# A gated depthwise-convolution block on eight cores: a new order of its steps, with the convolution done pair by pair

## The chip, the cores and the metric

The program runs on all 8 cores of one Trainium2 chip. Each core works on its own half image and exchanges nothing with the others. The metric is the device time of the slowest core in microseconds. Matmuls run on TensorE (PE; its weight loads are listed as PEld), elementwise work on VectorE (DVE), ScalarE (ACT) and GpSimd (POOL), and every transfer is issued by SyncE (SP, its queue SPq).

## The reference

For x of shape (4, 128, 128, 512) (batch, channels, rows, time), all in float32:

```python
y = x * rsqrt(mean(x**2, axis=1) + 1e-6) * g_norm      # over the 128 channels
ab = einsum('oc,bcft->boft', w_in, y) + b_in           # 128 -> 512 channels
a, b = ab[:, :256], ab[:, 256:]
y = a * sigmoid(b)                                     # 256 channels
y = depthwise 3x3 convolution(y, w_dw) + b_dw          # rows padded 1/1, time 2/0
y = silu(y)
out = einsum('co,boft->bcft', w_out, y) + b_out        # 256 -> 128 channels
return x + out
```

## The kernel before

Each core has one half image: 64 output rows of 512 points, with the 128 channels on the partitions. Rows are worked in pairs: 33 **fronts** (pairs of input rows, shifted up by one row, since an output pair needs a row above and one below; the first front has one row) and 32 output pairs. One front passes these stages:

- **Norm.** ACT squares x (L454), PE sums over the channels (L814), DVE scales the sums to a row of mean squares `ms_row` (L670), a small transfer spreads it over partitions (`gather_ms`, L232), POOL takes the power -0.5 (`inverse_rms`, L368). The result goes to device memory (`send_rinv`, L243) and is broadcast back to all partitions (`spread_rinv`, L254). POOL multiplies (`normalise`, L376), then the product is split into a high part (ACT, `xn_high`, L464) and a low part (POOL, `xn_low`, L383), because a product of two float32 values is made of three matmuls on split parts (low x high, high x high, high x low).
- **Input projection and gate.** Four units per front, one for each row and each half of the 256 channels. A unit is three matmuls into the bank `p_b` and three into a bank `p_a` (L803), a tanh and an affine step on ACT (L475, L478: together the sigmoid), and a multiply on DVE (`gate`, L688).
- **Convolution, first 128 channels.** The gated rows are moved between partitions (`move_y`, L267, four transfers) into `yb`, so that each group of 32 channels stands with its two rows and two time phases on 128 partitions. The result is split (ACT L486, POOL L391) and convolved by matmuls with block weights (`conv`, L857 and L861), for a **quad** of two pairs at once, in 4 groups of 32 channels. ACT applies the silu into `zb` (`silu_block`, L496), and `move_z` (L278, four transfers) moves it back into `z0`.
- **Convolution, second 128 channels.** One tap by ACT (`first_tap`, L508) and eight by DVE (`tap`, L704) into a PSUM tile, then silu (`silu_taps`, L517).
- **Output projection.** Both halves are split (`z1_high` L528, `z0_high` L537, and on POOL `z1_low` L400, `z0_low` L407), six matmuls per row are summed (`project_out`, L886), and DVE adds the bias and x (`add_residual`, L723). x is loaded a second time for this (`load_residual`, L291). The store follows (L297).

Every engine runs a list written out by hand, in order: loops over a step `k`, with semaphores between the engines. In step `k` of the main loop the input projection is at front `k-2`, the taps at pair `k-4`, the convolution by matmuls at a quad that begins at pair `k-6` or `k-7`, the output projection at pair `k-9`. Since `silu_block` of a quad writes the only buffer `zb`, it waits for the transfers of the quad before:

```python
act.wait_ge(blk_ready, n + 1)
if quad >= 1:
    act.wait_ge(z_moved, Z_MOVES * quad)
```

After the last front, the kernel has a written-out ending in which six output pairs and six convolution groups are left to PE.

## Time and profile before

| | us |
|---|---|
| median of 3 runs (587.9 to 595.43) | 592.18 |
| the profiled execution, its own time | 592.61 |
| span of its slowest core (core 1) | 590.7 |
| spans of the 8 cores | 581.3 to 590.7 |
| PE busy, share of the span | 88% |
| DVE | 85% |
| ACT | 75% |
| POOL | 73% |
| DMA queue 1, share of 16 engines | 69.5% |

The profile is one execution, on its slowest core. Busy time counts instructions from start to end, and neighbours overlap a little in their ends; so where the pace of a chain is wanted, the distance from one start to the next is the better number. The span and the execution's own time differ by 1.9 us, which lies around the program. No engine is busy all the time, so the waits between them decide, and they are read in order of time.

### The profile page before, as it was taken

To read this page: it belongs to the slowest core of one execution; us is meant where nothing else is said; L and a number is where in the kernel's file an instruction comes from. 1 tells how busy PE (TensorE), PEld (TensorE's weight loads), DVE (VectorE), ACT (ScalarE), POOL (GpSimd) and SP (SyncE) were. 2 spreads that over 40 slices of the span, in tenths; PEclk is the share of its full clock that TensorE was granted. 3 is DMA by queue.
4 is the path that set the end of the run, shared out by engine and by line. 5 is a ranking of instruction groups with operands and counts; after the bars stand their busy time and mean duration, and the time that the engine had idled before them with its cause. 6 is when DMAs were issued, how large, how long until landed. Compare 5 with 4: busy or idle time off the path is not lost.

```text
span 590.7 us, 7627 instructions; the slowest of 8 cores (581.3 to 590.7 us)
## 1 busy us (share of the span) xinstructions
PE 521.7 (88%) x2340; PEld 400.1 (68%) x2340; DVE 502.7 (85%) x561; ACT 445.6 (75%) x566; POOL 432.0 (73%) x201
## 2 busy tenths in 40 slices
PE   2475699699999999999999899998999899897995
PEld 0343466477877888777777677776767687675773
DVE  4567999897998889898989979898989999797754
ACT  3476789696969888888979699896979696884641
POOL 3326776796979869696979787897979789763830
PEclk9997899888888888888999989998999999997998
DMA  4446545859686877868686759879796968545854
GB/s 118 120 123 122 134 119 121 182 131 213 176 219 166 201 210 164 222 169 207 181 211 204 180 178 199 225 148 210 185 232 150 227 143 191 166 95 156 242 153 173
DMA packets 65722, 102.90 MB, mean 174 GB/s; under 512 B 15380, under 2 KB 48788, under 8 KB 65684
## 3 DMA queue, kind: packets, MB, share of 16 engines
q1 hardware_dynamic: 65684, 102.43, 69.5%
q8 instruction: 19, 0.31, 0.2%
q14 instruction: 19, 0.16, 0.1%
HBM read 51.28 MB, written 16.91 MB: 115 GB/s over the span
## 4 chain that ended last, share of the span: by engine, by line
PE 43%; DMA 16%; DVE 10%; issue 10%; SPq 9%; POOL 8%; ACT 4%; ACTq 0%; DVEq 0%; POOLq 0%
PE p_blk L857 14%; DMA z<-zb 9%; PE p_b L803 8%; PE p_o L886 7%; PE p_a L803 7%; DVE p_tap L704 6%; SPq L278 5%; PE p_blk L861 4%; DMA ms_sb<-ms_row 3%; DVE y L688 2%; SPq L267 2%; DMA yb<-y 2%; POOL rinv L368 2%; POOL yb_lo L391 2%; POOL xn_lo L383 2%
## 5 line engine op out<-in xcount | busy, mean ns | idle before, releaser
L704 DVE SCALAR_TENSOR_TENSOR p_tap<-y,wdw,p_tap 128x1024 f32<-128x1024 f32 (+1 forms) x202 | 247.4, 1229 | 2.4
L688 DVE SCALAR_TENSOR_TENSOR y<-p_a,bin_sb,sig 128x512 f32<-128x512 f32 x130 | 96.9, 746 | 50.5 <-issue 29.3
L475 ACT ACTIVATE sig<-p_b,bin_half 128x512 f32<-128x512 f32 x117 | 79.7, 682 | 35.4 <-PE p_b L803 34.1
L391 POOL TENSOR_TENSOR yb_lo<-yb,yb_hi 128x1024 fp32r<-128x1024 f32 x33 | 72.5, 2196 | 44.8 <-ACT yb_hi L486 44.8
L857 PE MATMUL p_blk<-yb_hi,block_lo 128*128 128x512 f32 x198 | 83.8, 423 | 24.1 <-ACT zb L496 23.9
L368 POOL TENSOR_TENSOR rinv<-ms_sb,neg_half 128x8 f32<-128x8 f32 x33 | 64.8, 1963 | 47.6 <-DMA ms_sb<-ms_row 47.6
L478 ACT ACTIVATE sig<-sig,half 128x512 f32<-128x512 f32 x130 | 94.2, 724 | 4.3
L376 POOL TENSOR_TENSOR xn<-xr,rinv_b 128x1024 f32<-128x1024 f32 x30 | 73.3, 2442 | 20.1 <-DMA rinv_b<-rinv_dram 19.9
L400 POOL TENSOR_TENSOR z_lo<-z,z_hi 128x1024 fp32r<-128x1024 f32 x30 | 73.1, 2437 | 18.3 <-ACT z_hi L528 18.3
L857 PE MATMUL p_blk<-yb_lo,block_hi 128*128 128x512 f32 x198 | 82.9, 419 | 0.0
L857 PE MATMUL p_blk<-yb_hi,block_hi 128*128 128x512 f32 x198 | 82.5, 416 | 0.0
L496 ACT ACTIVATE zb<-p_blk,bblk 128x512 f32<-128x512 f32 x61 | 41.2, 675 | 51.1 <-DMA z<-zb 49.2
L383 POOL TENSOR_TENSOR xn_lo<-xn,xn_hi 128x1024 fp32r<-128x1024 f32 x30 | 72.1, 2402 | 6.0 <-ACT xn_hi L464 6.0
L407 POOL TENSOR_TENSOR z_lo<-z,z_hi 128x1024 fp32r<-128x1024 f32 x28 | 68.1, 2431 | 4.8 <-ACT z_hi L537 4.8
L803 PE MATMUL p_b<-xn_hi,win_lo 128*128 128x512 f32 x117 | 53.5, 457 | 19.4 <-POOL xn_lo L383 8.8
L857 PEld LDWEIGHTS p_blk<-yb_hi,block_lo 128*128 128x128 f32 x198 | 40.2, 203 | 38.3 <-issue 29.4
L704 DVE SCALAR_TENSOR_TENSOR p_tap<-y,wdw,z 128x1024 f32<-128x1024 f32 (+1 forms) x42 | 63.8, 1539 | 0.7
L803 PE MATMUL p_a<-xn_hi,win_lo 128*128 128x512 f32 x130 | 55.4, 426 | 6.4 <-DVE y L688 6.3
L803 PE MATMUL p_a<-xn_hi,win_hi 128*128 128x512 f32 x130 | 53.8, 414 | 0.0
L803 PE MATMUL p_a<-xn_lo,win_hi 128*128 128x512 f32 x130 | 53.7, 413 | 0.0
L464 ACT ACTIVATE xn_hi<-xn 128x1024 fp32r<-128x1024 f32 (+1 forms) x33 | 34.2, 1036 | 22.2 <-DVE xn L655 13.8
L803 PEld LDWEIGHTS p_b<-xn_hi,win_lo 128*128 128x128 f32 x117 | 24.0, 205 | 38.6 <-issue 19.9
(125 smaller groups left out, 1093.0 us busy)
## 6 DMA issues: line engine op xcount, KB each, us to landing
xr<-x SPq DMA_DIRECT2D x35, 512.0 KB, 5.2
yb<-y SPq DMA_DIRECT2D x132, 128.0 KB, 4.2
rinv_b<-rinv_dram SPq DMA_DIRECT2D x32, 512.0 KB, 7.1
z<-zb SPq DMA_DIRECT2D x60, 256.0 KB, 4.7
res<-x SPq DMA_DIRECT2D x29, 512.0 KB, 8.8
out<-res SPq DMA_DIRECT2D x29, 512.0 KB, 5.4
y<-zb SPq DMA_DIRECT2D x4, 256.0 KB, 4.5
out<-xr SPq DMA_DIRECT2D x2, 512.0 KB, 2.7
```

The costliest lines, as they stand in the source:

```text
L368: nc.gpsimd.tensor_tensor(rinv[:, m % 2, :], ms_sb[:, m % 2, :], neg_half[:, :], ALU.pow).then_inc(rinv_ready, 1)
L376: nc.gpsimd.tensor_tensor(xn[:, :], xr[:, m % X_SLOTS, :], rinv_b[:, :], ALU.mult).then_inc(xn_ready, 1)
L383: nc.gpsimd.tensor_tensor(xn_lo[:, m % 2, :], xn[:, :], xn_hi[:, m % 2, :].bitcast(fp32), ALU.subtract).then_inc(xn_lo_ready, 1)
L391: nc.gpsimd.tensor_tensor(yb_lo[:, s, :, 1:1 + TB], yb[:, :, :], yb_hi[:, s, :, 1:1 + TB].bitcast(fp32), ALU.subtract).then_inc(yb_lo_read ...
L400: nc.gpsimd.tensor_tensor(low, z1_by_phase(m), high.bitcast(fp32), ALU.subtract).then_inc(z1_lo_ready, 1)
L407: nc.gpsimd.tensor_tensor(z0_lo[:, m % 2, :, :], z0_place(m // 2)[:, m % 2, :, :], z0_hi[:, m % 2, :, :].bitcast(fp32), ALU.subtract).then ...
L475: nc.scalar.activation(s, b_bank(n)[:, :], ACT.Tanh, bias=bin_half[:, HB + h:HB + h + 1], scale=0.5).then_inc(tanh_ready, 1)
L478: nc.scalar.activation(s, s, ACT.Identity, bias=half[:, 0:1], scale=0.5).then_inc(sig_ready, 1)
L688: nc.vector.scalar_tensor_tensor(out=y, in0=a, scalar=bin_sb[:, h:h + 1], in1=s, op0=ALU.add, op1=ALU.mult).then_inc(y_ready, 1)
L704: last = nc.vector.scalar_tensor_tensor(out=after[:, r:r + n, :], in0=y1[:, at:at + n, kw:kw + T], scalar=wdw[:, kh * KW + kw:kh * KW + kw ...
L803: ins = nc.tensor.matmul(psum, w, v, start=i == 0, stop=i == len(todo) - 1)
L857: last = nc.tensor.matmul(bank, w, v[:, s:s + 2, g, dj:dj + TB], start=start, stop=stop)
```

## The change

The change writes a new order of the same steps, with other buffers:

- The convolution is done per pair, not per quad. Its matmuls have 256 columns and not 512, and there are twice as many. `silu_block` works on 128x256, four times per step. `zb` has two buffers, one for even and one for odd pairs, so `silu_block` of pair m waits for the transfers of pair m-2.
- The lag is shorter. In step `s` the input projection is at front `s`, the taps and the convolution at pair `s-2`, the output projection at pair `s-3`. There are 36 steps, from 0 to 35, and no written-out ending.
- `z1` has two slots and not five, `z0_hi`, `z0_lo`, `z1_hi` and `z1_lo` one each. `z1_high` and `z0_high` therefore wait until the output projection of the pair before has ended.
- x stays in nine slots. The residual is added in place and stored from there; the second load of x is gone.
- `rinv_b`, `xsq` and `ms_row` have two buffers. Four fronts are normalised ahead (`FAST = 4`).
- `project_out` does the three matmuls of the tap half first and waits for the block half only after them. It uses one bank `p_o`, and a second one only for the last pair.
- The units of a front are ordered by channel half first (both rows of the first half, then both of the second), and `move_y` is split by row.

```diff
-X_SLOTS, RES_SLOTS, Y1_PAIRS, BLOCK_SLOTS, Z1_SLOTS, SIG_SLOTS = 3, 2, 3, 5, 5, 2
-FILLED = 6
-FIRST_OUT = 9
-FAST = 3
+X_SLOTS, Y1_SLOTS, BLOCK_SLOTS, SIG_SLOTS = 9, 4, 3, 3
+FAST = 4
...
-            def silu_block(quad, g):
-                if not valid(quad, PAIRS // 2):
-                    return
-                n = G * quad + g
+            def silu_block(m, g):
+                if not valid(m, PAIRS):
+                    return
+                n = G * m + g
                 act.wait_ge(blk_ready, n + 1)
-                if quad >= 1:
-                    act.wait_ge(z_moved, Z_MOVES * quad)
-                nc.scalar.activation(zb[:, g, :, :], conv_bank(n), ACT.Silu, bias=bblk[:, g:g + 1]
+                if m >= 2:
+                    act.wait_ge(z_moved, Z_MOVES * (m - 1))
+                else:
+                    act.wait_ge(blocks_ready, 2)
+                nc.scalar.activation(zb[:, m % 2, g, :], conv_bank(n), ACT.Silu, bias=bblk[:, g:g + 1]
                                      ).then_inc(zb_ready, 1)
...
+                todo = [(dp, dj, w, v) for dp in range(2) for dj in range(2)
+                        for w, v in ((block_lo, yb_hi), (block_hi, yb_hi), (block_hi, yb_lo))]
+                for i, (dp, dj, w, v) in enumerate(todo):
+                    last = nc.tensor.matmul(conv_bank(n), w[:, g, dp, dj, :],
+                                            v[:, (m + dp) % BLOCK_SLOTS, g, dj:dj + TB],
+                                            start=i == 0, stop=i == len(todo) - 1)
                 last.then_inc(blk_ready, 1)
...
+            for s in range(2, STEPS):
+                silu_taps(s - 3)
+                z1_high(s - 3)
+                sigmoid(s, 0)
+                silu_block(s - 2, 0)
+                z0_high(s - 3)
+                sigmoid(s, 1)
+                xn_high(s + 1)
+                silu_block(s - 2, 1)
+                sigmoid(s, 2)
+                silu_block(s - 2, 2)
+                square(s + 3)
+                sigmoid(s, 3)
+                block_high(s)
+                silu_block(s - 2, 3)
+                first_tap(s - 1)
...
+            for s in range(2, STEPS + 1):
+                add_residual(s - 4, 1)
+                if s > 2:
+                    mean_squares(s + 2)
+                tap(s - 2, 0)
+                gate(s, 0)
+                tap(s - 2, 1)
+                tap(s - 2, 2)
+                gate(s, 1)
+                tap(s - 2, 3)
+                gate(s, 2)
+                tap(s - 2, 4)
+                tap(s - 2, 5)
+                add_residual(s - 3, 0)
+                tap(s - 2, 6)
+                gate(s, 3)
+                tap(s - 2, 7)
...
+            for s in range(2, STEPS):
+                project_in(s, 0)
+                conv(s - 2, 0)
+                project_in(s, 1)
+                conv(s - 2, 1)
+                project_in(s, 2)
+                conv(s - 2, 2)
+                project_out(s - 3, 0)
+                project_in(s, 3)
+                conv(s - 2, 3)
+                project_out(s - 3, 1)
+                sum_squares(s + 3)
```

Three places of the order bear on the argument. The first is POOL, one step of the middle of the program. `z_lo` with `z1_hi_ready` is `z1_low`, with `z0_hi_ready` it is `z0_low`. Before:

```order
L376 TENSOR_TENSOR xn<-xr,rinv_b 128x1024 [waits xn_lo_ready,rinv_in]
L368 TENSOR_TENSOR rinv<-ms_sb,neg_half 128x8 [waits rinv_out0,ms_moved0]
L400 TENSOR_TENSOR z_lo<-z,z_hi 128x1024 [waits z1_hi_ready]
L391 TENSOR_TENSOR yb_lo<-yb,yb_hi 128x4x256 [waits yb_hi_ready]
L383 TENSOR_TENSOR xn_lo<-xn,xn_hi 128x1024 [waits xn_hi_ready]
L407 TENSOR_TENSOR z_lo<-z,z_hi 128x1024 [waits z0_hi_ready]
```

And now:

```order
L340 TENSOR_TENSOR xn<-xr,rinv_b 128x1024 [waits xn_lo_ready,rinv_in1]
L363 TENSOR_TENSOR z_lo<-z,z_hi 128x1024 [waits z1_hi_ready]
L370 TENSOR_TENSOR z_lo<-z,z_hi 128x1024 [waits z0_hi_ready]
L332 TENSOR_TENSOR rinv<-ms_sb,neg_half 128x8 [waits rinv_out0,ms_moved0]
L347 TENSOR_TENSOR xn_lo<-xn,xn_hi 128x1024 [waits xn_hi_ready]
L355 TENSOR_TENSOR yb_lo<-yb,yb_hi 128x4x256 [waits yb_hi_ready]
```

The six instructions are the same. `rinv` has moved behind both `z_lo`, and `yb_lo` to the end of the step.

The second place is SP, the same step. `ms_sb` is `gather_ms`, `rinv_dram` is `send_rinv`, `rinv_b` is `spread_rinv`, `yb` is `move_y`, `z` is `move_z`. Before, a step with the transfers of a quad:

```order
L278 DMA z<-zb 128x2x256 [waits z0_lo_ready,zb_ready]
L278 DMA z<-zb 128x2x256 x3
L297 DMA out<-res 128x1024 [waits o_ready]
L243 DMA rinv_dram<-rinv 128x8 [waits xn_ready,rinv_ready]
L222 DMA xr<-x 128x1024 [waits xn_ready]
L254 DMA rinv_b<-rinv_dram 128x1024 [waits xn_ready,rinv_out1]
L291 DMA res<-x 128x1024 [waits stored1]
L267 DMA yb<-y 32x4x256 [waits yb_lo_ready,y_ready]
L267 DMA yb<-y 32x4x256 x3
L232 DMA ms_sb<-ms_row 128x1x8 [waits rinv_ready,ms_read]
```

And now:

```order
L220 DMA ms_sb<-ms_row 128x1x8 [waits rinv_ready,ms_read]
L272 DMA out<-xr 128x1024 [waits o_ready]
L211 DMA xr<-x 128x1024 [waits stored0,stored1]
L256 DMA yb<-y 32x4x256 [waits yb_lo_ready,y_ready]
L256 DMA yb<-y 32x4x256
L230 DMA rinv_dram<-rinv 128x8 [waits rinv_in1,rinv_ready]
L256 DMA yb<-y 32x4x256 [waits yb_lo_ready,y_ready]
L256 DMA yb<-y 32x4x256
L240 DMA rinv_b<-rinv_dram 128x1024 [waits xn_ready,rinv_out1]
L265 DMA z<-zb 128x1x256 [waits z0_lo_ready,zb_ready]
L265 DMA z<-zb 128x1x256 x3
```

The second load of x is gone. The transfers of `y` stand on both sides of `send_rinv`, and those of `z` are in every step, with half the bytes.

The third place is ACT, from the silu of the taps to the second sigmoid. Before, the silu of the taps stands two thirds into a step's work and `z1_high` half a step behind it:

```order
L496 ACTIVATE zb<-p_blk,bblk 128x512 [waits z_moved,blk_ready]
L517 ACTIVATE z1<-z1,bdw_sb 128x1024 [waits tap_done]
L475 ACTIVATE sig<-p_b,bin_half 128x512 [waits y_ready,b_ready]
L478 ACTIVATE sig<-sig,half 128x512 [waits tanh_ready]
L454 ACTIVATE xsq<-xr 128x1024 [waits ms_ready,x_loaded1]
L528 ACTIVATE z1_hi<-z1 128x1024 [waits p_o_ready,z1_ready]
L475 ACTIVATE sig<-p_b,bin_half 128x512 [waits y_ready,b_ready]
```

And now:

```order
L470 ACTIVATE z1<-z1,bdw_sb 128x1024 [waits tap_done]
L479 ACTIVATE z1_hi<-z1 128x1024 [waits p_o_ready,z1_ready]
L427 ACTIVATE sig<-p_b,bin_half 128x512 [waits y_ready,b_ready]
L430 ACTIVATE sig<-sig,half 128x512 [waits tanh_ready]
L450 ACTIVATE zb<-p_blk,bblk 128x256 [waits z_moved,blk_ready]
L487 ACTIVATE z0_hi<-z0 128x1024 [waits p_o_ready,z_moved]
L427 ACTIVATE sig<-p_b,bin_half 128x512 [waits y_ready,b_ready]
```

Both now stand ahead of the first sigmoid of a step, and the silu waits for the tap that ended DVE's step just before it.

## Rows read from the trace of the kernel before

**Rows 1.** The page's busy times, with their share of the span.

```profile
PE 521.7 (88%) x2340; PEld 400.1 (68%) x2340; DVE 502.7 (85%) x561; ACT 445.6 (75%) x566; POOL 432.0 (73%) x201
```

**Rows 2.** Waits over the whole span: engine, line, releaser: us in total, times, longest.

```profile
ACT zb L496 <- DMA z<-zb: 49.2, 15, 5.3
PE p_blk L857 <- ACT zb L496: 23.9, 11, 4.2
```

**Rows 3.** One line's instructions: ns min/median/max, first and last start.

```profile
L383 POOL TENSOR_TENSOR xn_lo<-xn,xn_hi x30: 2349/2404/2430, 52.6 to 520.6; 128x1024 fp32r<-128x1024 f32 x30
...
L803 PE MATMUL p_a<-xn_lo,win_hi x130: 387/397/632, 22.1 to 544.4; 128*128 128x512 f32 x130
...
L368 POOL TENSOR_TENSOR rinv<-ms_sb,neg_half x33: 1635/1713/2642, 10.9 to 496.2; 128x8 f32<-128x8 f32 x33
```

**Rows 4.** PE in order of time, full clock: start, us, instruction.

```profile
308.99 0.39 PE L857 MATMUL p_blk<-yb_lo,block_hi 128*128 128x512 f32 x1
309.22 0.41 PE L861 MATMUL p_blk<-yb_hi,block_lo 128*128 128x256 f32 x2
309.46 0.41 PE L861 MATMUL p_blk<-yb_hi,block_hi 128*128 128x256 f32 x2
```

**Rows 5.** Window 200 to 220 us: busy of each engine, granted clock, DMA.

```profile
200.00:220.00 20.00, 20.00 (x96) 16.52 (x95) 17.14 (x19) 17.00 (x23) 14.59 (x7) 0.81 0.76 190
```

**Rows 6.** PE in order of time, in that stretch.

```profile
211.29 0.43 PE L857 MATMUL p_blk<-yb_hi,block_hi 128*128 128x512 f32 x1
211.55 0.43 PE L857 MATMUL p_blk<-yb_lo,block_hi 128*128 128x512 f32 x1
```

**Rows 7.** POOL in order of time.

```profile
319.95 2.44 POOL L400 TENSOR_TENSOR z_lo<-z,z_hi 128x1024 fp32r<-128x1024 f32 x1
322.35 2.21 POOL L391 TENSOR_TENSOR yb_lo<-yb,yb_hi 128x1024 fp32r<-128x1024 f32 x1
324.51 2.42 POOL L383 TENSOR_TENSOR xn_lo<-xn,xn_hi 128x1024 fp32r<-128x1024 f32 x1
```

**Rows 8.** ACT in order of time; in brackets the idle time before.

```profile
306.90 0.69 ACT L496 ACTIVATE zb<-p_blk,bblk 128x512 f32<-128x512 f32 x1 [2.88 <-DMA z<-zb]
307.49 1.05 ACT L486 ACTIVATE yb_hi<-yb 128x1024 fp32r<-128x1024 f32 x1
...
314.80 1.14 ACT L517 ACTIVATE z<-z,bdw_sb 128x1024 f32<-128x1024 f32 x1
315.85 0.67 ACT L475 ACTIVATE sig<-p_b,bin_half 128x512 f32<-128x512 f32 x1
316.55 0.72 ACT L478 ACTIVATE sig<-sig,half 128x512 f32<-128x512 f32 x1
...
318.13 1.12 ACT L528 ACTIVATE z_hi<-z 128x1024 fp32r<-128x1024 f32 x1
```

**Rows 9.** DVE in order of time.

```profile
525.40 2.60 DVE L704 SCALAR_TENSOR_TENSOR p_tap<-y,wdw,p_tap 128x1024 f32<-128x1024 f32 x2
527.91 0.75 DVE L688 SCALAR_TENSOR_TENSOR y<-p_a,bin_sb,sig 128x512 f32<-128x512 f32 x1
528.57 1.27 DVE L704 SCALAR_TENSOR_TENSOR z<-y,wdw,p_tap 128x1024 f32<-128x1024 f32 x1
```

**Rows 10.** SP's queue in order of time: issues.

```profile
311.69 2.52 SPq L267 DMA_DIRECT2D yb<-y  x4
...
320.01 0.33 SPq L243 DMA_DIRECT2D rinv_dram<-rinv  x1
320.38 0.43 SPq L222 DMA_DIRECT2D xr<-x  x1
```

**Rows 11.** Transfers issued from 311 to 314 us: KB each, median us to landing.

```profile
yb<-y SPq DMA_DIRECT2D x4, 128.0 KB, 4.0
```

**Rows 12.** The same, from 326 to 329 us.

```profile
yb<-y SPq DMA_DIRECT2D x4, 128.0 KB, 3.2
```

**Rows 13.** The same, from 298 to 302.4 us.

```profile
z<-zb SPq DMA_DIRECT2D x4, 256.0 KB, 4.7
```

More of the change, by code:

```diff
@@ L281, in load_residual, with move_z @@
+            def move_z(m):
                 if not valid(m, PAIRS):
                     return
-                place, loaded, _ = residual(m)
-                if residual_place(m) is not None:
-                    sp.wait_ge(xn_ready, FRONTS)
-                elif m < RES_SLOTS:
-                    sp.wait_ge(wout_ready, 1)
-                    sp.wait_ge(built, 8)
-                else:
-                    sp.wait_ge(stored[m % RES_SLOTS], 16 * (m // RES_SLOTS))
-                sp.dma_start(place, x[:, ROWS * m:ROWS * (m + 1), :]).then_inc(loaded, 16)
+                sp.wait_ge(zb_ready, G * (m + 1))
+                if m >= 2:
+                    sp.wait_ge(z0_lo_ready, m - 1)
+                for q in range(ROWS * PH):
+                    sp.dma_start(z0[:, m % 2, q, :], zb[q * Q:(q + 1) * Q, m % 2, :, :]).then_inc(z_moved, 16)
@@ L546, in _ @@
-            nc.scalar.activation(xsq[:, 0:T], xr[:, 0, 0:T], ACT.Square)
+            act.wait_ge(half_ready, 1)
+            nc.scalar.activation(sig[:, 0, 0:1], half[:, 0:1], ACT.Silu).then_inc(warm, 1)
+            act.wait_ge(warm, 1)
             for m in range(FAST):
                 square(m)
-            act.wait_ge(half_ready, 1)
             xn_high(0)
             blocks_high(0)
-            sigmoid(0, 1, 0)
+            sigmoid(0, 0)
             xn_high(1)
-            square(3)
-            sigmoid(0, 1, 1)
+            sigmoid(0, 1)
@@ L556, in _ @@
             xn_high(2)
-            for k in range(FAST, FILLED):
-                sigmoid(k - 2, 0, 0)
-                sigmoid(k - 2, 0, 1)
-                square(k + 1)
-                if k > FAST:
-                    xn_high(k - 1)
-                block_high(k - 3)
-                sigmoid(k - 2, 1, 0)
-                first_tap(k - 3)
-                sigmoid(k - 2, 1, 1)
-                if k == FAST + 1:
-                    blocks_high(1)
-                silu_taps(k - 5)
-            for k in range(FILLED, STEPS):
-                quad, g = (k - 6) // 2, 2 * (k % 2)
-                sigmoid(k - 2, 0, 0)
-                square(k + 1)
-                z1_high(k - 8)
-                sigmoid(k - 2, 0, 1)
-                silu_block(quad, g)
-                block_high(k - 3)
-                xn_high(k - 1)
-                sigmoid(k - 2, 1, 0)
-                z0_high(k - 8)
-                first_tap(k - 3)
-                sigmoid(k - 2, 1, 1)
-                silu_block(quad, g + 1)
-                silu_taps(k - 5)
@@ L602, in _ @@
-            z1_high(E - 1)
-            z0_high(E - 2)
-            z0_high(E - 1)
+            square(4)
+            sigmoid(1, 0)
+            sigmoid(1, 1)
+            blocks_high(1)
+            block_high(0)
+            sigmoid(1, 2)
+            first_tap(0)
+            block_high(1)
+            sigmoid(1, 3)
+            for s in range(2, STEPS):
[14 more added lines that the diff above has]
+                first_tap(s - 1)
@@ L718, in add_residual @@
                     return
[L719 to L725 removed]
+                n = ROWS * m + r
@@ L733, in _ @@
             build_blocks(1, 0, 0)
+            normalise(0)
             build_blocks(1, 0, 1)
-            normalise(0)
-            mean_squares(2)
             xn_low(0)
+            normalise(1)
+            xn_low(1)
+            gate(0, 0)
+            normalise(2)
+            gate(0, 1)
+            xn_low(2)
+            build_blocks(0, 1, 0)
+            build_blocks(0, 1, 1)
+            gate(1, 0)
             build_blocks(1, 1, 0)
+            gate(1, 1)
             build_blocks(1, 1, 1)
-            normalise(1)
@@ L785, in _ @@
-            for i in range(len(TAPS)):
-                tap(E - 1, i)
-                if i < 1 + ROWS:
-                    add_residual(*((E - 7, 1), (E - 6, 0), (E - 6, 1))[i])
-                if i == 5:
-                    dve.wait_ge(z0_lo_ready, E - 4)
-                    z0_low(E - 4)
-            for m in range(E - 5, E):
-                for r in range(ROWS):
-                    add_residual(m, r)
-                if m + 2 < E:
-                    z0_low(m + 2)
+            gate(1, 2)
```

575 lines of the change are left out of this document (222 added, 353 removed).

## The prediction

> **What bounds the kernel now.** I read the busy times first [rows 1]: PE 88% and DVE 85% of 590.7 us. Neither is full, so I went to the waits [rows 2]. The longest is ACT at `silu_block`, 49.2 us in 15 waits, for the transfers z<-zb; PE waits 23.9 us behind it for the bank that this silu frees. The reader should see one of them in [rows 8]: at 306.90 ACT has idled 2.88 us, and `yb_hi` starts only after it. It comes once per quad, and a quad is two steps.
>
> The pace comes from [rows 3]. Front 3 can be projected when its `xn_lo` ends, at 52.6 + 2.4 = 55.0 us; the last input projection ends at about 544.6. That is 489.6 us for 30 fronts, **16.3 us per step**. The rest, 590.7 - 544.6 = 46.1 us, is the ending.
>
> **The step after, by busy time.** PE: 36 matmuls of 512 columns at 0.23 us from start to start (308.99 to 309.22) and 48 of 256. A 256-column pair takes 0.24 (309.22 to 309.46), so each costs 0.12 [rows 4]; 36 x 0.233 + 48 x 0.12 = 14.2, with the sums over the channels under 15 us. Cutting the convolution into pairs thus costs PE 48 x 0.12 - 24 x 0.233 = 0.2 us per step, hidden by PE's idle time. If PE runs at a granted clock of 0.81, as from 200 to 220 us [rows 5], 512 columns take 0.26 [rows 6] and the step 16.8 us: then the cover is gone. That 0.81 lies between the clock's two levels of 1.2 and 2.4 GHz, nearer the upper. DVE: eight taps at 2.51 / 2, six short operations at 0.66 [rows 9], the mean square: 14.5 us. ACT gains two short silus per step: 256 columns cost between half of 0.59 and all of it (306.90 to 307.49 for 512 [rows 8]); I take 0.4, so 4 x 0.4 - 2 x 0.59 = +0.4 us, which its idle time covers as long as ACT is not the link of a chain. The load of x that disappears was never waited for long; I cost it at nothing, except that it leaves the queue shorter.
>
> **The wait that goes.** With two buffers of `zb`, the silu waits for the transfers of two pairs before, a whole step old. The 49.2 us on ACT vanish. That alone would give at most 49.2 / 31 = 1.6 us per step, so 14.7, about PE's own time. What is late next decides, and the shorter lag closes three loops, each with one turn per step.
>
> *Loop 1, taps.* The silu of the taps waits for DVE's last tap, and the first gate waits behind it: silu 1.14, `z1_high` 1.05, tanh 0.70, affine 0.72 [rows 8], handovers 0.3 (an estimate at 0.05 to 0.1 each: 315.85 + 0.67 to 316.55 is 0.03, and the wait for another engine is a little longer), then on DVE four gates and one residual at 0.66 and seven taps, 2.51 + 1.2 + 2.51 + 1.2 + 1.27 [rows 9]. 3.9 + 12.0 = 15.9; the third sigmoid comes about 0.2 late: **16.1 us**. Before, silu and tap had most of a step between them.
>
> *Loop 2, POOL.* `rinv` now stands behind `normalise`, `z1_low` and `z0_low`, and `move_y` of the second row stands behind `send_rinv`, so it leaves late. `block_high` waits for its landing, `block_low` for that, and the next `normalise` stands behind. 3 x 2.4 (319.95 to 322.35 [rows 7]; the three are of one size) + `rinv` 1.7 (its median [rows 3]) + send 0.37 (320.01 to 320.38) + first issue 2.52 / 4 = 0.63 [rows 10] + landing of the second + `yb_hi` 1.05 [rows 8] + `yb_lo` 2.2 [rows 7] + handovers 0.2 = 13.35 + landing. For the landing the rows give 4.0 with other transfers ahead [rows 11] and 3.2 without [rows 12]. After, only the few bytes of `rinv` go just ahead, so I take 3.4, near the quiet end: **16.8 us**, with ends 16.55 and 17.35. `xn_lo` fits into the landing.
>
> *Loop 3, z.* Last silu of a pair, three issues of z at 0.63 and the landing of the fourth, `z0_high` 1.05, `z0_low` 2.4, `rinv` 1.7, send 0.37, issue 0.63, landing of y, `yb_hi` 1.05, short silu 0.5, handovers 0.2. That is 9.8 + the two landings. Half the bytes of [rows 13] should land faster than its 4.7; it is the size of y, so again 3.4: 16.6 us. With 4.7 and 4.0 it is 18.5, with 3.2 twice 16.2.
>
> The Trainium skill (DMA: Bandwidth & Descriptors, "Anatomy of one DMA") puts one transfer at 2.0 us plus bytes over 436 GB/s, 2.3 us for 128 KB, measured on another issuing path. The rows, at 3.2 and 4.0, do not agree; by it, loop 2 would be 15.7 and loop 3 14.4, and the tap loop would decide.
>
> The step is the longest loop: **16.8 us**, against 16.3. Each step loses 0.5, though the largest wait is gone: it is turned into landings inside loops 2 and 3.
>
> **The ending.** From the end of the last input projection, 12 us into its step (two thirds of ACT's sigmoids and PE's four units lie before it): last silu of pair 30 at +3; z issues and landing 5.3; `z0_high` 1.05 and `z0_low` 2.4: +12; `project_out` of one row 1.4, since it stands ahead of the last convolution group, that group 1.45, silu 0.5: +15.4; z again 5.3, split 3.5: +24.2; the block half of one row and a full second row 2.1, residual 0.75, store and landing about 2.5: **29.7 us**, with 27 and 34 as ends. Before: 46.1. The six pairs left over are now two, so 16.4 us are gained.
>
> **The beginning.** Front 3 starts its step at 56.5 instead of 55.0: four fronts normalised ahead save about 4 us, but the first convolution (48 x 0.12 = 5.8 us) now stands ahead of it on PE. Ends: 52 and 60.
>
> **Sum.** Span = 56.5 + 29 T + 12 + 29.7; with the 1.9 us around it, 100.1 + 29 T. T = 16.8 gives **587 us**, against 592.6 of the profiled execution; the median, 592.2, is as good as the same. One tenth of T is 2.9 us, and that is why the rivals differ in T alone.
>
> **Rivals.**
>
> *Landings short (faster).* The second load of x is gone, transfers land at or under 3.2, `rinv` at its minimum of 1.64: T between 16.1 and 16.5, where the tap loop ends it. 100.1 + 29 x 16.3 = **573 us**. For it: [rows 12] lie in a running step. Against: all three loops must hit their low ends. The skill's rule above is this rival; there it would be 29 x 16.1 + 100.1 = 567. Chance 0.25.
>
> *The z and y landings pace the step (slower).* The place is loop 3: if the two landings reach 8.2 together (4.2 for z, behind the broadcast of `rinv`, and 4.0 for y), T is 18.0 and the time **622 us**. It decides from 7.2 together, where T is 17.0 and the time 593. For it: z was at 4.7 [rows 13], y at 4.0 in every second step, and every engine stands in one circle, so each disturbance is paid in full. Against: half the bytes, a shorter queue. Chance 0.2.
>
> *PE paces the step (slower).* The trace shows the 256-column matmuls only two by two with the same weights. A weight load takes 400.1 / 2340 = 0.17 us [rows 1]; if each new one had to end before its matmul, 48 x 0.17 instead of 48 x 0.12 would make PE's step 17.3. A stretch at 0.81 does the same to a part of the steps. T 17.5: **608 us**. Against: in [rows 4] a pair costs 0.24 although each half has a load of its own. Chance 0.1. The Trainium skill (TensorE: Matmul & The Clock Gate, "Back-to-back issue gap") says that the spacing is set by load and matmul together; with its 0.107 for each, in sequence, 48 matmuls would take 10.2 us. The rows' 0.12 speaks against a plain sum.
>
> *Forecast*, T from 16.5 to 17.3, 578 to 602 us: chance 0.45.
>
> **Numbers.** 587 us. A measurement of this kernel tells about 2% from no change, so faster is under 580 (T under 16.6): the first rival and a fifth of the forecast, 0.34. Slower is over 604 (T over 17.4): most of the two slow rivals, 0.25. Within: 0.41. The range 566 to 618 leaves out the slow end of the z loop (up to 18.5, 637 us) and little else.
>
> **What would show it.** The waits of ACT `zb` for z are gone. The distance of two `normalise` on POOL is 16.8. POOL waits for ACT `yb_hi` about 2 us in each step, ACT waits for the y transfers ahead of `yb_hi`, and SP stands at `send_rinv` before it may issue the second y. Pairs of 256-column matmuls stand 0.24 apart. The last store comes about 30 us after the last input projection. It is wrong if ACT waits at `z0_high` for several us per step (loop 3), if the first gate alone is late (loop 1), or if PE is busy throughout.

## The result, and the profile after

The changed kernel takes **623.86 us** (median of 4 runs, 620.3 to 625.78), the kernel before, timed beside it, 592.36 us (587.9 to 595.43). The ratio is **1.0531, with a 95% interval from 1.0448 to 1.0614**: slower. The forecast was 587 us, with a range from 566 to 618. It was wrong: the measured time lies above the range.

The page of the changed kernel (span 622.0 us on core 7; the eight cores lie between 614.7 and 622.0): busy times, and the chain that ended last by engine and by line.

```profile
PE 519.7 (84%) x2964; PEld 413.3 (66%) x2964; DVE 512.9 (82%) x554; ACT 462.4 (74%) x627; POOL 455.9 (73%) x204
...
POOL 61%; issue 27%; DVE 5%; DMA 2%; ACT 2%; PE 2%; SPq 1%; POOLq 0%; ACTq 0%; DVEq 0%
POOL xn L340 14%; POOL z_lo L370 11%; POOL xn_lo L347 11%; POOL yb_lo L355 11%; POOL rinv L332 8%; POOL z_lo L363 6%; DVE p_tap L625 3%; POOL block_lo L375 1%; DMA xr<-x 1%; DVE y L610 1%; SPq L280 1%; DVE z L625 1%; DMA yb<-y 1%; DMA z<-zb
```

Against [rows 1], in a span that is 31 us longer, PE is busy 2 us less, DVE 10 more, ACT 17 more and POOL 24 more, with three more instructions. The chain stands on POOL for 61% of the span, though POOL is busy for only 73%. An engine that is idle for a quarter of the time and still carries the chain may be part of a circle: it waits for something that waited for it. The waits, longest first in total (us, times, longest), name the partners; whether they close a circle is tested below. On the engines:

```profile
POOL yb_lo L355 <- ACT yb_hi L438: 126.0, 33, 18.8
DVE y L610 <- ACT sig L430: 57.3, 44, 8.3
ACT yb_hi L438 <- DMA yb<-y: 54.8, 29, 4.7
...
PE p_blk L735 <- POOL yb_lo L355: 39.8, 30, 8.3
...
ACT z_hi L487 <- DMA z<-zb: 7.9, 12, 2.5
```

and on SP's queue:

```profile
SPq L230 <- POOL rinv L332: 138.8, 32, 6.2
```

The two rows of [rows 2] have gone or shrunk: ACT no longer waits for z at `silu_block`, and PE waits 8.5 us for `zb`. In their place POOL waits for `yb_hi`, `yb_hi` for the y transfers, SP for `rinv`, once per step each. One step of POOL, in order of time (start, duration, in brackets the idle time before):

```profile
298.90 2.17 POOL L355 TENSOR_TENSOR yb_lo<-yb,yb_hi 128x1024 fp32r<-128x1024 f32 x1 [3.98 <-ACT yb_hi L438]
301.04 3.36 POOL L340 TENSOR_TENSOR xn<-xr,rinv_b 128x1024 f32<-128x1024 f32 x1
304.36 2.44 POOL L363 TENSOR_TENSOR z_lo<-z,z_hi 128x1024 fp32r<-128x1024 f32 x1
306.77 2.40 POOL L370 TENSOR_TENSOR z_lo<-z,z_hi 128x1024 fp32r<-128x1024 f32 x1
309.13 1.63 POOL L332 TENSOR_TENSOR rinv<-ms_sb,neg_half 128x8 f32<-128x8 f32 x1
310.73 2.41 POOL L347 TENSOR_TENSOR xn_lo<-xn,xn_hi 128x1024 fp32r<-128x1024 f32 x1
316.45 2.18 POOL L355 TENSOR_TENSOR yb_lo<-yb,yb_hi 128x1024 fp32r<-128x1024 f32 x1 [3.31 <-ACT yb_hi L438]
318.60 2.83 POOL L340 TENSOR_TENSOR xn<-xr,rinv_b 128x1024 f32<-128x1024 f32 x1
```

The link between the last two waits lies on SP's queue and on ACT, same step:

```profile
310.79 0.33 SPq L230 DMA_DIRECT2D rinv_dram<-rinv  x1
311.24 1.18 SPq L256 DMA_DIRECT2D yb<-y  x2
```

```profile
315.31 1.06 ACT L438 ACTIVATE yb_hi<-yb 128x1024 fp32r<-128x1024 f32 x1 [1.75 <-DMA yb<-y]
```

Read as one turn: `normalise` to `z1_low` 3.32, `z1_low` 2.41, `z0_low` 2.36, `rinv` 1.60, to the first y issue 0.51, that issue 0.59, landing of the second 3.48 (311.83 to 315.31), `yb_hi` with its handover 1.14, `yb_lo` 2.15. Sum **17.56 us**. This is loop 2 of the forecast, link by link, 0.8 longer than its 16.8.

**Where the 31 us are.** Each span splits at the first and the last start of `xn_lo`, as in [rows 3]. For the changed kernel that row is

```profile
L347 POOL TENSOR_TENSOR xn_lo<-xn,xn_hi x30: 2392/2408/2434, 64.1 to 571.0; 128x1024 fp32r<-128x1024 f32 x30
```

The table does the same for all kernels that were run; the step is the distance of the two starts over 29. The median counts every execution, while the ratio leaves out the few in which the cores of one die got a lower granted clock and ran longer (one of 4 for e1, two of 11 for f3, one of 6 for g1). It is taken against the kernel before as timed beside that run, whose medians lie between 590.75 and 592.57, so it need not be the quotient of two medians of this table.

| kernel | first `xn_lo` | step | rest after the last | span | median | ratio to before, 95% |
|---|---|---|---|---|---|---|
| before | 52.6 | 16.14 | 70.1 | 590.7 | 592.36 | |
| changed | 64.1 | 17.48 | 51.0 | 622.0 | 623.86 | 1.0531 (1.0448 to 1.0614) |
| second y ahead of `send_rinv` (e1) | 65.8 | 16.50 | 50.6 | 594.8 | 598.55 | 1.0139 (1.0104 to 1.0173) |
| `rinv` ahead of both `z_lo` (e2) | 66.5 | 16.33 | 50.9 | 591.0 | 591.29 | 1.0017 (0.9996 to 1.0039) |
| x of front 4 earlier (e3) | 59.7 | 17.43 | 51.0 | 616.2 | 617.30 | 1.0465 (1.0438 to 1.0492) |
| first tap not from SBUF (e4) | 63.8 | 16.60 | 51.8 | 596.9 | 599.24 | 1.0164 (1.0135 to 1.0194) |
| one more `pow` ahead of `rinv` (d1) | 65.5 | 19.01 | 49.4 | 666.1 | 666.12 | 1.1255 (1.1205 to 1.1306) |
| one more `pow` ahead of `yb_lo` (d2) | 65.9 | 17.40 | 49.1 | 619.6 | 622.11 | 1.0505 (1.0459 to 1.0551) |
| one `zb` buffer (f4) | 66.3 | 17.41 | 49.9 | 621.0 | 623.50 | 1.0500 (1.0433 to 1.0568) |
| e1, tap silu late (f1) | 65.5 | 16.48 | 49.0 | 592.4 | 595.00 | 1.0033 (0.9998 to 1.0068) |
| e2, e3, tap silu late (f2) | 60.1 | 16.53 | 49.0 | 588.5 | 590.85 | 0.9962 (0.9931 to 0.9993) |
| f2, output projection later (f3) | 59.8 | 16.47 | 50.4 | 587.9 | 589.71 | 0.9966 (0.9942 to 0.9991) |
| f3, convolution in two banks (g1) | 59.7 | 16.22 | 50.5 | 580.6 | 582.62 | 0.9836 (0.9793 to 0.9879) |

Changed against before: beginning +11.5, 29 steps x 1.34 = +38.9, rest -19.1: +31.3 us. The rest after the last `xn_lo` is shorter by 19.1, where the forecast's terms gave 26.0 (70.1 less 2.4 + 12 + 29.7); the step loses twice those 19.1. The pace before was 16.14, not the 16.3 of the forecast, whose 489.6 / 30 ends at the last input projection, 21.6 us behind its `xn_lo`.

### The profile page after: what moved, and what is told of

It reads as the page before. It is cut to its first block, busy times and chain, and to the rows that moved or that the text cites. A ratio compares the mean times of both kernels' runs of the same rounds, so it can differ in the third digit from the quotient of the medians.

```text
span 622.0 us, 9042 instructions; the slowest of 8 cores (614.7 to 622.0 us)
## 1 busy us (share of the span) xinstructions
PE 519.7 (84%) x2964; PEld 413.3 (66%) x2964; DVE 512.9 (82%) x554; ACT 462.4 (74%) x627; POOL 455.9 (73%) x204
## 4 chain that ended last, share of the span: by engine, by line
POOL 61%; issue 27%; DVE 5%; DMA 2%; ACT 2%; PE 2%; SPq 1%; POOLq 0%; ACTq 0%; DVEq 0%
POOL xn L340 14%; POOL z_lo L370 11%; POOL xn_lo L347 11%; POOL yb_lo L355 11%; POOL rinv L332 8%; POOL z_lo L363 6%; DVE p_tap L625 3%; POOL block_lo L375 1%; DMA xr<-x 1%; DVE y L610 1%; SPq L280 1%; DVE z L625 1%; DMA yb<-y 1%; DMA z<-zb 1%; PE p_blk L735 0%
## 5 line engine op out<-in xcount | busy, mean ns | idle before, releaser
L735 PE MATMUL p_blk<-yb_hi,block_lo 128*128 128x256 f32 x500 | 147.5, 295 | 48.3 <-POOL yb_lo L355 39.8
L355 POOL TENSOR_TENSOR yb_lo<-yb,yb_hi 128x1024 fp32r<-128x1024 f32 x33 | 72.1, 2185 | 126.0 <-ACT yb_hi L438 126.0
L735 PEld LDWEIGHTS p_blk<-yb_hi,block_lo 128*128 128x128 f32 x500 | 95.8, 192 | 75.6 <-POOL yb_lo L355 44.9
L735 PE MATMUL p_blk<-yb_hi,block_hi 128*128 128x256 f32 x500 | 142.6, 285 | 0.0
L735 PE MATMUL p_blk<-yb_lo,block_hi 128*128 128x256 f32 x500 | 142.4, 285 | 0.0
L427 ACT ACTIVATE sig<-p_b,bin_half 128x512 f32<-128x512 f32 x125 | 85.1, 681 | 24.6 <-PE p_b L691 24.5
L735 PEld LDWEIGHTS p_blk<-yb_hi,block_hi 128*128 128x128 f32 x500 | 95.8, 192 | 3.0
L735 PEld LDWEIGHTS p_blk<-yb_lo,block_hi 128*128 128x128 f32 x500 | 96.1, 192 | 0.0
L340 POOL TENSOR_TENSOR xn<-xr,rinv_b 128x1024 f32<-128x1024 f32 x30 | 94.5, 3150 | 0.0
L363 POOL TENSOR_TENSOR z_lo<-z,z_hi 128x1024 fp32r<-128x1024 f32 x32 | 83.4, 2606 | 11.8 <-ACT z_hi L479 11.8
L438 ACT ACTIVATE yb_hi<-yb 128x1024 fp32r<-128x1024 f32 x33 | 35.0, 1061 | 54.8 <-DMA yb<-y 54.8
L450 ACT ACTIVATE zb<-p_blk,bblk 128x256 f32<-128x256 f32 x125 | 57.8, 462 | 19.8 <-PE p_blk L735 19.7
L638 DVE SCALAR_TENSOR_TENSOR xr<-p_o,bout_sb,xr 128x512 f32<-128x512 f32 x62 | 46.3, 746 | 8.6 <-PE p_o L758 8.6
```

The costliest lines, as they stand in the source:

```text
L340: nc.gpsimd.tensor_tensor(xn[:, :], front(m), rinv_b[:, m % 2, :], ALU.mult).then_inc(xn_ready, 1)
L355: nc.gpsimd.tensor_tensor(yb_lo[:, s, :, 1:1 + TB], yb[:, :, :], yb_hi[:, s, :, 1:1 + TB].bitcast(fp32), ALU.subtract).then_inc(yb_lo_read ...
L363: nc.gpsimd.tensor_tensor(z1_lo[:, :, :, :], by_phase(m), z1_hi[:, :, :, :].bitcast(fp32), ALU.subtract).then_inc(z1_lo_ready, 1)
L427: nc.scalar.activation(s, b_bank(n)[:, :], ACT.Tanh, bias=bin_half[:, HB + h:HB + h + 1], scale=0.5).then_inc(tanh_ready, 1)
L735: last = nc.tensor.matmul(conv_bank(n), w[:, g, dp, dj, :], v[:, (m + dp) % BLOCK_SLOTS, g, dj:dj + TB], start=i == 0, stop=i == len(todo) ...
```

## The experiments

**Is the place of `rinv` and of the second y the step's length?** The first two kernels undo one part each of the order that closes the circle. `e1` issues both rows of y ahead of `send_rinv`:

```diff
                 move_y(s, 0)
+                move_y(s, 1)
                 if s + 2 >= FAST:
                     send_rinv(s + 2)
-                move_y(s, 1)
```

> Only SP's order changes: in each step the two y transfers of the second row are issued ahead of send_rinv, not behind it. Theory A (the step is the POOL loop through rinv, send_rinv, the late y transfers, yb_hi, yb_lo): the second row's gate ends at about 7.8 us into a step and rinv at 10.7, so the transfers leave about 3 us earlier, POOL's wait for yb_hi (126 us in all) falls to under a third, and the tap loop at about 16.3 us takes over from 17.5: 29 x 1.2 = 34 us less, about 590. Rival B (POOL, at 14 us of work, and DMA landings pace it anyway, or the z transfers do): the wait reappears at z0_high or at the broadcast of rinv, and the time stays at 615 to 625. Rival C (the tap loop and ACT's order pace it): no change either, with ACT then idle ahead of the silu of the taps.

Measured 598.55 us, step 16.50 against 17.48. The direction is that of theory A, the sizes are not: about 590 us was expected, and POOL's wait for `yb_hi` falls from 126.0 only to 84.5 us, not under a third. A new wait stands at the place where the tap loop would show, ACT's silu waiting for DVE's last tap, with 27.0 / 32 = 0.84 us per turn:

```profile
ACT z L470 <- DVE z L625: 27.0, 32, 1.8
```

`e2` leaves SP alone and puts `rinv` ahead of both `z_lo`:

```diff
                 normalise(s + 1)
+                inverse_rms(s + 2)
                 z1_low(s - 3)
                 z0_low(s - 3)
-                inverse_rms(s + 2)
```

> Only POOL's order changes: inverse_rms stands directly behind normalise, ahead of z1_low and z0_low. Theory A: rinv and send_rinv are out of the way of the second y transfers, which then leave on their gate; the loop through rinv is cut. But z0_low ends 1.6 us later, and PE needs it for the output projection that stands ahead of the fourth unit. So about 16.5 to 17.0 us per step, 592 to 610. Rival B and C as for the first run: 615 to 625.

Measured 591.29 us, just under the bottom of what was expected, step 16.33. So one order of six POOL instructions is worth 32 us. DVE now has no idle time left; the window from 200 to 300 us (us, busy and count of PE, PEld, DVE, ACT, POOL, granted clock, share and GB/s of DMA):

```profile
200.00:300.00 100.00, 95.17 (x561) 76.53 (x562) 99.06 (x95) 85.08 (x117) 83.90 (x38) 1.00 0.59 159
```

That is 16.2 us of DVE's work in a step of 16.33, where the forecast had 14.5. The difference is one instruction, the first tap, which takes 3.07 us here and not 1.28 (why is shown below with `e4`): 14.5 + 1.8 = 16.3. In `e1` DVE is busy for 98.2 us of the same window. So what is next after loop 2 is DVE's own work, lengthened, as much as any circle through it. The new order has a price elsewhere, too: `z0_low` starts 9.6 us after `yb_lo` and not 7.9, and the output projection now waits for it, for 28.1 us in all against 4.3 in the changed kernel.

```profile
ACT sig L427 <- PE p_b L691: 44.2, 33, 2.2
...
PEld p_o L758 <- POOL z_lo L370: 28.1, 29, 2.4
```

**Is it POOL's path, or POOL's load?** Two kernels add the same instruction, a `pow` on a 128x8 scratch tile, once per step. `d1` has it ahead of `rinv`, where it would be in the circle, `d2` between `xn_lo` and `yb_lo`, in the time in which y is in flight.

```diff
                 z0_low(s - 3)
+                pool.wait_ge(padded, s - 2)
+                nc.gpsimd.tensor_tensor(scratch[:, :], unit_in[:, :], neg_half[:, :], ALU.pow).then_inc(padded, 1)
                 inverse_rms(s + 2)
```

```diff
                 xn_low(s + 1)
+                pool.wait_ge(padded, s - 2)
+                nc.gpsimd.tensor_tensor(scratch[:, :], unit_in[:, :], neg_half[:, :], ALU.pow).then_inc(padded, 1)
                 block_low(s)
```

> The changed kernel with one more POOL instruction per step, a power on a 128x8 tile like rinv (1.6 us), on a tile that nothing reads, placed directly ahead of rinv. Theory A (a loop through rinv, send_rinv, the second y transfers, yb_hi and yb_lo sets the step): all of it shows, 30 x 1.6 = 48 us, about 670. Rival B (POOL or its total work is no bound, something else paces): under 15 us.

> The same extra POOL instruction, placed behind xn_lo and ahead of yb_lo, where POOL waits 3.3 us for yb_hi. Theory A: it hides in that wait, 622 to 627. Rival (POOL's total work sets the step): the same 48 us as in the run before, about 670.

The same 1.64 us of work, by place. `d1`, POOL in order of time:

```profile
301.12 2.17 POOL L358 TENSOR_TENSOR yb_lo<-yb,yb_hi 128x1024 fp32r<-128x1024 f32 x1 [3.00 <-ACT yb_hi L443]
...
311.39 1.63 POOL L399 TENSOR_TENSOR scratch<-unit_in,neg_half 128x8 f32<-128x8 f32 x1
312.99 1.63 POOL L335 TENSOR_TENSOR rinv<-ms_sb,neg_half 128x8 f32<-128x8 f32 x1
...
320.00 2.18 POOL L358 TENSOR_TENSOR yb_lo<-yb,yb_hi 128x1024 fp32r<-128x1024 f32 x1 [3.02 <-ACT yb_hi L443]
```

and the wait ahead of `yb_lo` in `d2`:

```profile
POOL yb_lo L358 <- ACT yb_hi L443: 75.7, 33, 19.7
```

In `d1` the idle time is still 3.0 and the step 1.53 longer (19.01): 666.12 us, +42. In `d2` the wait falls from 126.0 to 75.7, by 50 us of the 54 that the 33 instructions take, and the time stays (622.11). So work inside loop 2 is paid nearly in full, the same work outside it is not, and taking work out of it helps (e1, e2): loop 2 is the bound of the changed kernel, and POOL's busy time is not.

**Why 17.5 and not 16.8?** The two durations that don't fit the forecast are `normalise` and the first tap. Both in the groups by line and form (count | us in total, mean ns | idle before), changed kernel:

```profile
L340 POOL TENSOR_TENSOR xn<-xr,rinv_b 128x1024 f32<-128x1024 f32 x30 | 94.5, 3150 | 0.0
...
L363 POOL TENSOR_TENSOR z_lo<-z,z_hi 128x1024 fp32r<-128x1024 f32 x32 | 83.4, 2606 | 11.8 <-ACT z_hi L479 11.8
```

```profile
L625 DVE SCALAR_TENSOR_TENSOR p_tap<-y,wdw,p_tap 128x1024 f32<-128x1024 f32 x184 | 236.3, 1284 | 2.4
L625 DVE SCALAR_TENSOR_TENSOR p_tap<-y,wdw,z 128x1024 f32<-128x1024 f32 x24 | 46.8, 1949 | 6.2 <-ACT z L461 5.8
```

Taps that add to `p_tap`, in PSUM, take 1.28. The first tap reads y and `z`, both in SBUF, and takes 1.95. In order of time, DVE:

```profile
300.26 1.90 DVE L625 SCALAR_TENSOR_TENSOR p_tap<-y,wdw,z 128x1024 f32<-128x1024 f32 x1 [1.37 <-ACT z L461]
...
318.00 3.99 DVE L625 SCALAR_TENSOR_TENSOR p_tap<-y,wdw,z 128x512 f32<-128x512 f32 x2 [0.58 <-ACT z L461]
```

Beside the POOL rows above: POOL's `yb_lo` runs until 301.07; the tap, issued at 300.26, ends 1.09 after that, at 302.16; `normalise`, issued at 301.04, ends at 304.40, 2.24 after the tap. Each instruction ends a little less than its undisturbed duration after the other engine's: 1.09 against 1.28, 2.24 against 2.4. At 318.00 the tap comes in two halves, shown as one row of 3.99. They run beside `yb_lo` (to 318.63) and `normalise` (to 321.43) and end at 321.99, as they would if they took turns with them; the row does not show the halves apart. The rows agree with the Trainium skill (SBUF — State Buffer, "Who interferes with whom"): a DVE instruction with two inputs in SBUF contends with a GpSimd one that reads SBUF, and the order of issue decides which of the two is blocked.

`e4` lets the first tap read `p_tap` and leaves the rest alone; `p_tap` is set to zero once at the start, and ACT's tap is left out of the sum.

```diff
+            nc.vector.memset(p_tap[:, :, :], 0.0)
...
-                before, after = z if i == 0 else p_tap, z if i == len(TAPS) - 1 else p_tap
+                before, after = p_tap, z if i == len(TAPS) - 1 else p_tap
```

> The first DVE tap of each pair reads the PSUM tile p_tap instead of z1 in SBUF, so that only one of its two tensor operands lies in SBUF; the value of ACT's tap is left out of the sum. Everything else, waits and counts included, is as in the changed kernel. Theory F (normalise on POOL takes 3.36 us and not 2.4 because it runs beside this tap, which itself takes 1.9 and not 1.28, and normalise lies in the POOL loop): both fall to 2.4 and 1.28, the step by about 0.9 us, 29 x 0.9 = 26 us, to about 598. Rival G (normalise is slow because of the transfers that run beside it, or it does not lie in the loop): normalise stays at 3.3, or it falls and the time stays within 5 us of 624.

Measured 599.24 us, step 16.60. The first of these rows is `normalise` now:

```profile
L340 POOL TENSOR_TENSOR xn<-xr,rinv_b 128x1024 f32<-128x1024 f32 x30 | 71.7, 2391 | 2.0 <-DMA rinv_b<-rinv_dram 2.0
...
L626 DVE SCALAR_TENSOR_TENSOR p_tap<-y,wdw,p_tap 128x1024 f32<-128x1024 f32 x208 | 266.9, 1283 | 3.3 <-ACT z L461 0.9
```

`normalise` loses 0.76 and `z1_low` 0.15 (2606 to 2456); the step loses 0.88. The two mean losses on POOL are the whole gain. POOL's wait for `yb_hi` is as long as before (126.6 us against 126.0), so loop 2 is still the bound. With the operands apart it has the length that was forecast for it, 16.8, less 0.2.

**Is the second buffer of `zb` worth anything?** `f4` takes it back, and with it the wait for the transfers of the pair just before returns.

```diff
-                if m >= 2:
-                    act.wait_ge(z_moved, Z_MOVES * (m - 1))
+                if m >= 1:
+                    act.wait_ge(z_moved, Z_MOVES * m)
...
-                nc.scalar.activation(zb[:, m % 2, g, :], conv_bank(n), ACT.Silu, bias=bblk[:, g:g + 1]
+                nc.scalar.activation(zb[:, 0, g, :], conv_bank(n), ACT.Silu, bias=bblk[:, g:g + 1]
```

> The changed kernel with a single zb buffer again: silu_block of pair m waits for the z transfers of pair m-1. Theory H (the two buffers are worth little here, since z0_high stands directly behind silu_block and waits for the same transfers, which land within 0.2 us of silu_block's turn): 622 to 630. Rival (the second buffer is what removed the 49 us of waits before): with 31 waits of 1 to 3 us, 650 or more.

Measured 623.50 us, the same. The wait is there and small:

```profile
ACT zb L450 <- DMA z<-zb: 9.3, 15, 1.2
```

So the second buffer did not take the 49.2 us of [rows 2] away: in the new order 9.3 come back without it. What did is open. The transfer per pair, with half the bytes, and the new places of `silu_block` are left, and neither was undone by itself.

**The beginning.** In the changed kernel ACT waits 7.80 us for x of front 4, whose load stands on SP's queue behind `spread_rinv(3)`:

```profile
38.19 1.06 ACT L407 ACTIVATE xsq<-xr 128x1024 f32<-128x1024 f32 x1 [7.80 <-DMA xr<-x]
```

`e3` moves that one line.

```diff
             spread_rinv(1)
+            load(4)
             send_rinv(2)
...
             spread_rinv(3)
-            load(4)
```

> Only the beginning changes: the load of front 4 is issued after the second broadcast (about 16 us) and not after the fourth (31 us). Theory D (the 10 us that front 3 comes late are, for 7.8 us, ACT's wait for this load at the square of front 4, which stands ahead of the sigmoids of front 1): that wait vanishes and the time falls by 5 to 8 us, to about 617. Rival E (SP's order, with the y transfers of front 1 behind yb_lo of front 0, and the block weights on DVE set the beginning): under 3 us.

Measured 617.30 us, 6.6 less; `xn_lo` begins 4.4 earlier (59.7), and the span is 5.8 shorter. The step is the same within 0.05. The intervals of the two ratios overlap (1.0448 to 1.0614, 1.0438 to 1.0492), so the time alone would not show the gain. The start of `xn_lo` does: it lies between 59.7 and 60.1 in the four kernels with the early load, and between 63.8 and 66.5 in the eight without.

**What holds the step at 16.3 to 16.5?** By the forecast's loop 1 it would be the tap loop: the silu of the taps waits for DVE, and the first gate stands behind it on ACT. `f1` is e1 with that silu behind the first sigmoid, `f2` the same on e2 and e3 together.

```diff
             for s in range(2, STEPS):
+                sigmoid(s, 0)
                 silu_taps(s - 3)
                 z1_high(s - 3)
-                sigmoid(s, 0)
                 silu_block(s - 2, 0)
```

> The first experiment (y transfers ahead of send_rinv) and, on ACT, the silu of the taps and z1_high moved behind the first sigmoid of the step. Theory A (with the POOL loop cut, the tap loop paces: tap, silu, z1_high, sigmoid, gate): the first gate no longer waits for DVE's last tap, the loop loses 2.2 us of its length, and the step falls from 16.5 to between 15.6 and 16.0, so 598 becomes 575 to 588. Rival (DVE's and POOL's work with their mutual slowing is the floor already): 595 to 600.

> Three moves in one: rinv ahead of z1_low on POOL, the early load of front 4, the silu of the taps behind the first sigmoid. If each cause is its own: 591 - 6.5 (load) - 29 x 0.3 to 0.6 (tap loop) = 567 to 576. If the output projection's wait for z0_low ahead of PE's fourth unit paces the step instead (28 us of waits in the second experiment): about 585, since z0_low comes no earlier.

**Both missed.** `f1` took 595.00 us and `f2` 590.85. The first lies where its expectation put the rival, that DVE's and POOL's work with their mutual slowing is the floor already (595 to 600), the second where neither of its two readings did. The steps are 16.48 and 16.53, against 16.50 and 16.33 without the edit. The tap loop is cut and the step gains nothing, so that loop was not alone at its length; what `f1` gains on `e1` in span, 2.4 us, lies mostly in the rest after the last `xn_lo` (49.0 against 50.6). Nor is the rival's floor what holds it now, since DVE is idle again for 4.7 of 100 us in `f1` (window 200 to 300). The chain that ended last moved, in `f1`, from DVE (41% of the span in e1) to PE and ACT:

```profile
PE 43%; ACT 27%; issue 17%; DVE 4%; DMA 3%; POOL 3%; SPq 2%; POOLq 0%; ACTq 0%; DVEq 0%
```

Two waits in `f1` were smaller in the changed kernel (24.5 us in 34, and 8.5 in 26):

```profile
ACT sig L427 <- PE p_b L691: 54.7, 61, 1.6
...
PE p_blk L735 <- ACT zb L450: 31.9, 58, 0.7
```

PE waits for ACT's silu and ACT for PE's next unit, about twice per step each. `f3`, planned together with `f1` and `f2`, takes the output projection for the reason, since it stands ahead of a unit, and moves it behind.

```diff
                 conv(s - 2, 2)
-                project_out(s - 3, 0)
                 project_in(s, 3)
+                project_out(s - 3, 0)
                 conv(s - 2, 3)
```

> As the run before, and on PE the first row's output projection stands behind the fourth unit of the input projection, not ahead of it. If PE's wait for z0_low held the fourth sigmoid: its wait for PE (44 us in the second experiment) falls under 20 and the time is 5 to 15 us below the run before, 555 to 570. If DVE is the floor: within 3 us of it.

**The output projection was not the reason:** 589.71 us, step 16.47, where 555 to 570 was expected. The time lies within the 3 us of `f2` that the expectation gave to DVE as the floor, but DVE is busy for only 90.6 of 100 us here, so that is not shown either. ACT's wait for PE falls from 56.2 to 38.3 and not under 20, PE's wait for `zb` stays at 32.0 in 58. That one has a plain reading in the program: all convolution groups but the last three go through one bank, so a group can't begin before the silu of the group ahead has read it. `g1` is f3 with the second group of each pair in another bank (`p_norm`, free there), so that neighbours no longer share one.

```diff
     def conv_bank(n):
-        return (p_blk, p_a[0], p_a[1], p_b)[n - LAST_CONV if n > LAST_CONV else 0][:, 0:TB]
+        if n <= LAST_CONV:
+            return (p_norm if n % G == 1 else p_blk)[:, 0:TB]
+        return (p_blk, p_a[0], p_a[1], p_b)[n - LAST_CONV][:, 0:TB]
...
+                elif g == 1:
+                    pe.wait_ge(ms_read, min(m + 5, FRONTS))
                 elif n >= 1:
-                    pe.wait_ge(zb_ready, n)
+                    pe.wait_ge(zb_ready, n - 1 if g == 2 else n)
```

> As f3, and the second convolution group of each pair goes to the bank p_norm, not p_blk, so that PE does not wait for the silu of the group before. In f3 PE waits about 0.7 and 0.45 us per step there, and the first sigmoid of a step then waits for PE (38 us in all). If PE's list is the bound of f3: 15.4 to 16.0 us per step, 562 to 580. If DVE's list (about 15.7 with the slowed first tap) or DMA landings are: 580 to 588.

Measured **582.62 us, 0.9836 of the kernel before (0.9793 to 0.9879)**: the only version here that is more than 1% better than the kernel before, by 1.6%, which is still less than the 2% that the forecast asks of a change. PE's wait for `zb` is gone from the list, the step falls from 16.47 to 16.22, and 29 x 0.25 = 7.3 us is the whole gain in span (587.9 to 580.6). So the shared bank cost 0.25 us per step in this order. The time lies in the range that was expected if DVE's list or DMA landings are the next bound (580 to 588), above that for PE (562 to 580). Which of them it is stays open, as DVE is busy for 88.8 of 100 us and what is left is spread over four waits of nearly one size:

```profile
POOL rinv L334 <- DMA ms_sb<-ms_row: 59.5, 32, 7.0
DVE y L612 <- ACT sig L432: 59.3, 58, 8.4
...
ACT sig L429 <- PE p_b L693: 49.7, 32, 1.9
POOL yb_lo L357 <- ACT yb_hi L440: 49.2, 31, 12.5
```

## Why the prediction was wrong, step by step

**What bounds it, and that the wait is only moved: right.** The z wait vanished, and the step became longer, with the chain on POOL, SP's `send_rinv`, the y landing and `yb_hi` (e1, e2, d1). That the second buffer was what removes the wait was wrong (f4: 9.3 us of waits without it).

**The step, 16.8: mis-sized, 17.48, and with it 29 x 0.68 = 19.7 us.** The term that failed is "3 x 2.4 ... the three are of one size": it gave `normalise` 2.4 us without a row of its own and without asking what runs beside it. `z1_low` and `z0_low` took about that, `normalise` 3.15 on the mean, 3.36 in the step shown. The landing was 3.48 for 3.4, `yb_hi` and `yb_lo` right, sending 0.1 longer, `rinv` 0.1 shorter. `e4` shows the cause: the first tap, which waits for ACT, had moved to just where `normalise` runs. The trace of before held a warning that the prediction passed over, since it took one tap row with PSUM operands for all of them. In its groups by form the same tap is

```profile
L704 DVE SCALAR_TENSOR_TENSOR p_tap<-y,wdw,z 128x1024 f32<-128x1024 f32 x22 | 40.7, 1848 | 0.4
```

1848 ns where a tap from PSUM takes 1283. In before it was the tap that paid: `normalise` took 2.44 us on the mean there.

**The beginning, 56.5: failed, 66.5.** `load(4)` is the part of it that was tested (e3, 4.4 at `xn_lo` and 6.6 us in all). The forecast's sum for the beginning had no term for the place of that load. What makes the other 5.6 was not tested. In the changed kernel the first `yb_lo` starts at 45.97, and the next `yb_hi` waits for a y transfer:

```profile
53.93 1.06 ACT L438 ACTIVATE yb_hi<-yb 128x1024 fp32r<-128x1024 f32 x1 [4.66 <-DMA yb<-y]
```

**The last 12 + 29.7: 16.6 + 32.0.** The last `xn_lo` ends at 573.4, the last input projection at 590.0. PE reached the front's first unit 3.8 us after `xn_lo` (577.2), since a unit, a convolution group and an output projection of the step before still stood ahead; the forecast counted the step's own work alone. The ending ran from 590.0 to 622.0, inside its ends of 27 and 34 (the forecast's terms for it add up to 29.3, not 29.7), but on another path at first: the chain of waits runs over DVE's taps of the last pair until 606.1, not over the z transfers. It goes on over the silu, its split and the output projection:

```profile
606.13 1.16 ACT z L470
...
607.31 1.12 ACT z_hi L479
...
608.50 2.40 POOL z_lo L363
```

Sum of the misses against the forecast's own terms: 10.0 + 19.7 + 4.6 + 2.3 = 36.6 us, and 587.3 + 36.6 = 623.9, against 623.75 us of the profiled execution.

**PE's cost: right.** The convolution's 256-column matmuls, each with weights of its own, stand 0.12 apart, so the rival that PE paces the step is out; PE is idle for nearly 10 of the 100 us from 200 to 300 us. From 305.57:

```profile
305.57 0.28 PE L735 MATMUL p_blk<-yb_hi,block_lo 128*128 128x256 f32 x1
305.69 0.28 PE L735 MATMUL p_blk<-yb_hi,block_hi 128*128 128x256 f32 x1
305.81 0.28 PE L735 MATMUL p_blk<-yb_lo,block_hi 128*128 128x256 f32 x1
```

**The slow rival's time, 622, was met by another mechanism.** That time lay above the forecast's own range, though the rival had a chance of 0.2. It wanted z and y landings of 8.2 us together. The page's landings are 2.7 for z and 3.4 for y, 6.1 together, under the 7.2 from which it decides, and ACT waits only 7.9 us in all at `z0_high`. A hit on the number would have been no proof. The Trainium skill (DMA: Bandwidth & Descriptors, "Anatomy of one DMA") has a fit, measured on another issuing path, from which 2.3 us for 128 KB is an estimate; the two landings stand above it, z by 0.4 and y by 1.1.

**The fast rival** needed all three loops at their low ends. It named steps of 16.1 to 16.5, and 16.3 and 16.5 are what e2 and e1 show once loop 2 is cut. But with a beginning 10 us longer that is no longer fast: e2 ends level with before. Loop 1 at 16.1 was not shown to be the floor: DVE's work alone fills the step in e2, cutting the loop gave nothing (f1, f2), and undoing the shared bank brought 16.22.

**The signs named ahead.** Waits of ACT for z gone, waits for y ahead of `yb_hi`, SP at `send_rinv`, pairs 0.24 apart: all there. POOL's wait for `yb_hi` was put at about 2 us and is 3.3 to 4.0; by the forecast's own terms (send 0.37, issue 0.63, landing 3.4, `yb_hi` 1.05, less `xn_lo` 2.4) it had to be 3.1 and more.

## What to carry to other kernels

When a schedule is shortened, write down each circle, a chain of instructions and transfers that waits for its own last turn, with one turn per step. Place every instruction of an in-order engine in it: on POOL, one `rinv` placed two instructions too late cost 32 us, while as much work added in the waiting time cost nothing. Take the duration of an instruction from a row with the same operands in the same memories, and look at what will run beside it. When a circle is cut and the step does not move, look at which engine has lost its idle time and at the waits that grew: here PE's wait for the silu, 58 times, pointed at a shared bank.
